# Experts and combination of a decoder layer: signals per tile, loads issued in the experts' block, one group on three engines

## The edit

The second layer's sums go to two banks in turn, with a signal for each tile; VectorE scales a tile and GpSimd stores it as soon as its own signal has come, and from the third tile TensorE waits until the tile two before has been scaled. The loads of the result rows are issued at the end of the experts' block, on two queues, into memory that the attention's output held; the hidden layer lies there too. The combination is one group of sixteen tiles: GpSimd adds three batches and VectorE the fourth, statistics are taken batch by batch, and the norm is applied by VectorE (two tiles of each batch), ScalarE (one, in two steps) and GpSimd (one).

```diff
@@ expert_stage
-        ps_y = m.pb("ps_y", [P, 2, T])
+        ps_y = [m.pb(f"ps_y{k}", [P, T])[:].rearrange("p (n d) -> p n d", d=D) for k in range(2)]
-        y_done = Count(m.sem("y_done_e"), 1, 2)
+        y_done = Count(m.sem("y_done_e"), ST, 2)
 # sync
-                y_done.before(sp, e, 1, 2)
+                y_done.before(sp, e, ST, 2)
                 load_weights(sp, I, C, e, s)
+            sp.wait_ge(sent, 16 * ST * E)
+            load_results(sp, C, 0)
 # gpsimd
-                y_out.now(pool, e, ST + 1)
-                pool.sem_inc(held, 1)
                 for t in range(ST):
+                    y_out.now(pool, e, t + 2)
+                    pool.sem_inc(held, 1)
                     pool.indirect_dma_start(C["yrows"], bass.IndirectOffsetOnAxis(ap=to[s][:, t:t + 1], axis=0),
 # tensor
                 for t in range(ST):
+                    if t > 1:
+                        y_out.now(pe, e, t)
                     for c in range(FC):
                         if t == 0:
                             act_done.now(pe, e, c + 1)
-                        ins = pe.matmul(ps_y[:, t // NT, (t % NT) * P:(t % NT) * P + P], hT[:, c, t * P:(t + 1) * P],
+                        ins = pe.matmul(ps_y[t % 2][:, t // 2, :], hT[:, c, t * P:(t + 1) * P],
                                         wp[s][:, c, :], start=(c == 0), stop=(c == FC - 1))
-                y_done.done(ins)
+                    y_done.done(ins)
 # scalar
+            act.wait_ge(sent, 16 * ST * E)
+            load_results(act, C, 1)
 # vector
-                y_done.now(dve, e, 1)
                 y_kept.before(dve, e, 1, 2)
 ...
                 for t in range(ST):
-                    y_out.done(dve.tensor_scalar(ye[s][:, t, :], ps_y[:, t // NT, (t % NT) * P:(t % NT) * P + P],
-                                                 xe[s][:, t, D:D + 1], None, ALU.mult))
+                    y_done.now(dve, e, t + 1)
+                    y_out.done(dve.tensor_scalar(ye[s][:, t, :], ps_y[t % 2][:, t // 2, :], xe[s][:, t, D:D + 1], None, ALU.mult))
@@ combine_stage
-    GROUPS = 2
+    ON_DVE, ON_ACT = 2, 1
 # sync
             for b in range(B):
-                z_done.now(sp, b // BG, NT * (b % BG + 1))
+                for k, n in enumerate((ON_DVE, ON_ACT, NT - ON_DVE - ON_ACT)):
+                    sp.wait_ge(z_done[k], n * (b + 1))
 # gpsimd
+            for b in range(B - 1):
+                pool.wait_ge(C["got_in"][b], 32)
+                pool.tensor_tensor(both[:, batch(b), :], got[0][:, batch(b), :], got[1][:, batch(b), :], ALU.add).then_inc(both_done, 1)
+            step.now(pool, 0, norm_steps(TILES) + 1)
+            for b in range(B):
+                for t in range(b * NT + ON_DVE + ON_ACT, (b + 1) * NT):
+                    pool.tensor_scalar(z[:, t, :], y[:, t, :], norm.mv[:, t, 0:1], norm.root[:, t:t + 1],
+                                       ALU.subtract, ALU.mult).then_inc(z_done[2], 1)
 # scalar
+            act.activation(warm[:], C["ident"][:, 0:1], ACT.Identity)
+            step.now(act, 0, norm_steps(TILES) + 1)
+            for b in range(B):
+                for k, t in enumerate(range(b * NT + ON_DVE, b * NT + ON_DVE + ON_ACT), b * ON_ACT):
+                    act.activation(both[:, t, :], y[:, t, :], ACT.Identity, bias=neg[:, t:t + 1]).then_inc(shifted, 1)
+                    act.wait_ge(shifted, k + 1)
+                    act.activation(z[:, t, :], both[:, t, :], ACT.Identity, scale=norm.root[:, t:t + 1]).then_inc(z_done[1], 1)
 # vector
+            for b in range(B):
+                if b < B - 1:
                     dve.wait_ge(both_done, b + 1)
+                else:
+                    dve.wait_ge(C["got_in"][b], 32)
+                    y_done.done(dve.tensor_tensor(both[:, batch(b), :], got[0][:, batch(b), :], got[1][:, batch(b), :], ALU.add))
+                    y_done.now(dve, 0, b + 1)
+                y_done.done(dve.tensor_tensor(y[:, batch(b), :], both[:, batch(b), :], C["rows"][:, 0, batch(b), 0:D], ALU.add))
+                y_done.now(dve, 0, b + 1 if b < B - 1 else b + 2)
+                norm.tile_stats(dve, step, rows[batch(b)], b * NT)
+            norm.aggregate(dve, 0, step, held, rows)
+            step.done(dve.tensor_scalar(neg[:], norm.mv[:, :, 0], -1.0, None, ALU.mult))
+            norm.roots(dve, 0, step)
+            for b in range(B):
+                for t in range(b * NT, b * NT + ON_DVE):
+                    dve.tensor_scalar(z[:, t, :], rows[t], norm.mv[:, t, 0:1], norm.root[:, t:t + 1],
+                                      ALU.subtract, ALU.mult).then_inc(z_done[0], 1)
```

More of the change, by code:

```diff
@@ L8 @@
+import math
 from contextlib import ExitStack
@@ L273, in moments, with tile_stats, aggregate @@
     def moments(self, dve, i, step, held, tiles):
-        for k, t in enumerate(tiles):
+        self.tile_stats(dve, step, tiles)
+        self.aggregate(dve, i, step, held, tiles)
+    def tile_stats(self, dve, step, tiles, first=0):
+        for k, t in enumerate(tiles, first):
             step.done(dve.bn_stats(self.stats[0:t.shape[0], k, :], t))
+    def aggregate(self, dve, i, step, held, tiles):
         step.own(dve, i, held)
@@ L1705, in load_weights, with result_tiles, load_results @@
     eng.dma_start(C["wp"][s][:], I["c_proj"][bass.ds(e, 1)].rearrange("e (c p) d -> p (e c) d", p=P)).then_inc(C["we_in"][s], 16)
+def result_tiles(C, k):
+    n = TILES * D // T
+    return C["oall"][:, k * n:(k + 1) * n, :].rearrange("p a n -> p (a n)").rearrange("p (t d) -> p t d", d=D)
+def load_results(eng, C, k):
+    for b in range(B):
+        eng.dma_start(result_tiles(C, k)[:, b * NT:(b + 1) * NT, :],
+                      C["yrows"][(k * B + b) * T:(k * B + b + 1) * T, :].rearrange("(n p) d -> p n d", p=P)
+                      ).then_inc(C["got_in"][b], 16)
 def expert_stage(nc, I, C):
@@ L1714, in expert_stage @@
         xeT = [m.sb(f"xeT{s}", [P, CAP]) for s in range(2)]
-        hT = m.sb("hT", [P, FC, CAP])
+        hT = C["oall"][:, 5 * TILES * D // T:5 * TILES * D // T + FC * CAP // T, :].rearrange("p a n -> p (a n)").rearrange("p (c n) -> p c n", c=FC)
         ye = [m.sb(f"ye{s}", [P, ST, D]) for s in range(2)]
@@ L1814, in expert @@
                     if c == 0:
-                        y_done.before(act, e, 1)
+                        y_done.before(act, e, ST)
                     act_done.done(act.activation(hT[:, c, :].rearrange("p (k n) -> p k n", k=2), ps_h[c % 2][:, :, 0:N2], ACT.Gelu))
             turns(act, expert)
+            act.wait_ge(sent, 16 * ST * E)
+            load_results(act, C, 1)
         @block.vector
@@ L1845, in combine_stage @@
 def combine_stage(nc, C, out):
-    GROUPS = 2
-    BG, TG = B // GROUPS, TILES // GROUPS
+    ON_DVE, ON_ACT = 2, 1
     with ExitStack() as ctx:
         m = Mem(nc, ctx)
[L1851 to L1856, removed]
+        got, (both, y, z) = [result_tiles(C, k) for k in range(2)], [result_tiles(C, k) for k in range(2, 5)]
+        norm = Norm(m, "x3", TILES)
+        neg = m.sb("neg_mean", [P, TILES])
+        warm = m.sb("warm", [P, 1])
@@ L1857, in combine_stage, with batch @@
         both_done = m.sem("both_done")
-        y_done = Count(m.sem("yf_done"), BG)
-        step = Count(m.sem("stepf"), norm_steps(TG))
+        y_done = Count(m.sem("yf_done"), B + 1)
+        step = Count(m.sem("stepf"), norm_steps(TILES) + 1)
         held = m.sem("heldf")
-        z_done = Count(m.sem("z_done"), TG)
+        z_done = [m.sem(f"z_done{k}") for k in range(3)]
+        shifted = m.sem("shifted")
         stored = m.sem("storedf")
         block = ctx.enter_context(nc.Block())
[L1865 to L1869, removed]
+        def batch(b):
+            return slice(b * NT, (b + 1) * NT)
@@ L1871, in _ @@
         @block.sync
         def _(sp):
-            load(sp, 0)
             for b in range(B):
-                z_done.now(sp, b // BG, NT * (b % BG + 1))
-                sp.dma_start(out[b].rearrange("(n p) d -> p n d", p=P), z[:, b * NT:(b + 1) * NT, :]).then_inc(stored, 16)
+                for k, n in enumerate((ON_DVE, ON_ACT, NT - ON_DVE - ON_ACT)):
+                    sp.wait_ge(z_done[k], n * (b + 1))
+                sp.dma_start(out[b].rearrange("(n p) d -> p n d", p=P), z[:, batch(b), :]).then_inc(stored, 16)
@@ L1877, in _ @@
             sp.wait_ge(stored, 16 * B)
+        @block.gpsimd
+        def _(pool):
+            for b in range(B - 1):
[6 more added lines that the diff above has]
+                                       ALU.subtract, ALU.mult).then_inc(z_done[2], 1)
@@ L1879, in _ @@
         @block.scalar
         def _(act):
-            load(act, 1)
-        @block.gpsimd
-        def _(pool):
+            act.activation(warm[:], C["ident"][:, 0:1], ACT.Identity)
+            step.now(act, 0, norm_steps(TILES) + 1)
             for b in range(B):
-                pool.wait_ge(loaded[b], 32)
-                tiles = slice(b * NT, (b + 1) * NT)
```

(16 more changed lines are left out.)

## The computation

```python
# x: 4 x 512 x 128; 8 experts, top 2, cap = 640 rows an expert
...
exp_batches = jnp.einsum('tec,td->ecd', sec_mask, xt)
h = jax.nn.gelu(jnp.einsum('ecd,edf->ecf', exp_batches, c_fc), approximate=False)
exp_out = jnp.einsum('ecf,efd->ecd', h, c_proj)
out = cb_weight.reshape(T, N_EXP * cap) @ exp_out.reshape(N_EXP * cap, d)
...
x = _layernorm(x + _L0_ffn_ref(x, L0_ffn_w_g, L0_ffn_c_fc, L0_ffn_c_proj), axis=-1)
```

## The kernel as it stood

| | |
|---|---|
| time, median of 3 (lowest to highest) | 974.57 us (974.55 to 975.36) |
| profiled execution, its own time | 973.08 us |
| its span | 971.3 us |
| mean granted clock of TensorE, share of full speed | 0.94 |
| busy: TensorE / VectorE / ScalarE / GpSimd | 827.4 / 640.9 / 456.0 / 519.0 us |
| 8 second layers begin, in us from the span's start | 856.39 (first) to 926.95 (last) |
| combination, from its loads to the end | 945.30 to 971.3 |

### One profiled run, no edit

How to read it: one execution, slowest core, us unless ns; L and a number is a source line. 1 busy time by engine, 2 the same in 40 slices (tenths; PEclk the granted TensorE clock), 3 DMA queues, 4 the chain that set the end, 5 groups by cost and what they waited for, 6 DMA issues and landing times. The chain is left out here.

```text
span 971.3 us, 16518 instructions
## 1 busy us (share of the span) xinstructions
PE 827.4 (85%) x5488; PEld 503.2 (52%) x5488; DVE 640.9 (66%) x1078; ACT 456.0 (47%) x629; POOL 519.0 (53%) x360
## 2 busy tenths in 40 slices
PE   3768898986699999999999999999999985199930
PEld 3545565654455555555555555655565343077830
DVE  1666878776468878887888788878888457112216
ACT  1454566553446564656565555555565322033210
POOL 4121222110277777777787778686868607525432
PEclk9988999997899999999999999999999997599975
DMA  6990231213601110111011100111010011214304
GB/s 203 259 209 2 58 98 48 77 48 98 191 1 55 55 54 6 48 54 54 17 37 54 54 29 25 54 54 37 17 54 32 1 45 51 65 50 131 97 27 125
DMA packets 78394, 64.89 MB, mean 67 GB/s; under 512 B 5138, under 2 KB 66506, under 8 KB 78232
## 3 DMA queue, kind: packets, MB, share of 16 engines
q1 hardware_dynamic: 72632, 57.28, 20.6%
q0 software_dynamic: 3040, 6.11, 2.0%
q10 hardware_dynamic: 2688, 1.05, 0.5%
HBM read 35.59 MB, written 28.33 MB: 66 GB/s over the span
## 5 line engine op out<-in xcount | busy, mean ns | idle before, releaser
L1217 POOL TENSOR_TENSOR psum<-psum,probsx 128x1024 f32<-128x1024 f32 (+1 forms) x128 | 313.5, 2449 | 11.1
L395 DVE TENSOR_REDUCE halves<-mx 128x2 f32<-128x668 f32 x256 | 212.5, 851 | 72.3 <-PE mx L361 69.3
L1347 ACT ACTIVATE probsx<-sc 128x1024 f32<-128x1024 f32 x192 | 196.1, 1024 | 64.7 <-PE sc L1272 55.6
L1292 PE MATMUL sc<-probsx,v 128*64 128x512 f32 x640 | 154.7, 604 | 2.1 <-ACT probsx L1347 1.1
L1217 POOL TENSOR_TENSOR psum<-probsx 128x1024 f32<-128x1024 f32 x32 | 76.8, 2398 | 110.8 <-ACT probsx L1347 110.8
L1385 DVE RECIPROCAL rdenx<-denx 128x512 f32<-128x512 f32 x32 | 107.3, 3353 | 28.5 <-ACT denx L1357 28.5
L509 POOL TENSOR_SCALAR_AFFINE_SELECT probs<-probs 128x256 f32<-128x256 f32 x64 | 25.4, 410 | 138.7 <-ACT probs L888 138.7
L361 PE MATMUL mx<-ks,qs 64*128 64x334 f32 x512 | 83.7, 341 | 7.4 <-ACTq L237 7.4
L1292 PEld LDWEIGHTS sc<-probsx,v 128*64 128x64 f32 x640 | 39.2, 136 | 94.9 <-issue 69.6
L1266 PE MATMUL sc<-qs,ks 64*128 64x512 f32 x384 | 86.2, 442 | 0.4 <-ACT probsx L1347 0.4
L1270 PE MATMUL sc<-qs,ks 64*128 64x512 f32 x384 | 76.9, 392 | 0.0
(11 more groups left out here) (232 smaller groups left out, 1424.2 us busy)
## 6 DMA issues: line engine op xcount, KB each, us to landing
v<-vals SPq DMA_DIRECT2D x32, 384.0 KB, 3.4
vals<-vout SPq DMA_DIRECT2D x20, 512.0 KB, 3.3
w<-wpair SPq DMA_DIRECT2D x30, 256.0 KB, 4.0
xslots<-empty SPq DMA_DIRECT2D x16, 325.0 KB, 9.3
xe<-xslots SPq DMA_DIRECT2D x8, 325.0 KB, 3.2
yrows<-zero SPq DMA_DIRECT2D x4, 512.0 KB, 5.7
vals<-zero SPq DMA_DIRECT2D x4, 512.0 KB, 6.7
wf<-in_L_ffn_c_fc SPq DMA_DIRECT2D x8, 256.0 KB
```

Of the source, the lines that this page charges most:

```text
L395: self.maxed.done(dve.tensor_reduce(self.halves[:, k, t, :], self.mx[k][:, :, 0:HALF], AX_X, ALU.max, negate=True))
L1217: summed.done(pool.tensor_tensor(psum[s][rows, :, :], probs[rows, :, 0, :] if c == 1 else psum[s][rows, :, :], probs[rows, :, c, :], ALU.add))
L1292: last = pe.matmul(o_ps[head[h], :], v[s][:, c, head[h]], probs[:, h, c, :], start=(c == 0), stop=(c == FULL - 1))
L1347: expd.done(act.activation(probs[rows, :, c, :], sc[c % 2][rows, :, :], ACT.Exp, scale=CROSS_SCALE))
```

## Forecast, written ahead of the run

Bounds: TensorE's waits for rows in the experts' block, and the serial path after the last expert. Gains 3.5 + 4 + 2.5 + 2 = 12 us give 962.5 us, 8 times in 10 between 957 and 968.

## Measured

New time over old: 0.9861, so faster.

The changed kernel takes 960.68 us (median of four runs, 960.06 to 961.08), beside 974.56 us of the kernel before (972.34 to 975.36): 13.9 us less. The ratio is 0.9861, 95% interval 0.9844 to 0.9878. The profiled execution took 960.5 us and its span is 958.7 us, against 971.3 us. The mean granted clock of TensorE is the same (0.942 and 0.94; 1.00 in the experts' stretch of both traces).

A forecast was written before the change was run, and what follows sets the result against it.

The forecast's parts named there:

- All four parts of the forecast: Gains: earlier rows for the experts 3.5 us, earlier last stores 4, result loads inside the experts' block 2.5, one combination group 2.
- three terms: Last expert's stores beginning 4 us sooner, result loads inside the experts' block 2.5 us, one group in the combination net 2 us.
- the fourth: Experts' block: rows asked for about 1.1 us earlier, removing some 3.5 of TensorE's 4.1 us of waits.
- Rows of the next experts: Experts' block: scaling overlaps the matmuls, rows are asked for about 1.1 us earlier; 3.5 of 4.1 us of waits go.
- The last stores: Last expert: stores begin 7.4 us after their matmuls begin, could after some 2.4; 4 of the 5 us counted.
- Loads inside the block: Last store's issue to result loads, 4.9 us: loads issued inside the block skip the end of block, 2.5 us (estimate, half).
- One group: Combination: removes the second pass, 4.3 us of summed rows waiting for VectorE; some given back, net 2 us, an estimate.
- the three costs that were named: Combination, given back by one group: doubled aggregation, one sum moved to VectorE, four stores at the end instead of two.
- The strongest way to end slower: Experts' block: GpSimd stores 0.85 us apart, not 0.30, make 11.4 us per expert; about 979 us; slower in all 0.04.

## Afterwards

### Why the prediction was right

Forecast were 962.5 us and a gain of 12 us, in a range of 957 to 968; measured were 960.68 us and 13.9. The stretch from the first expert's second layer to the end, all that the change shortens, fell from 114.91 to 101.19 us, by 13.7. The main cause of the outcome is the signal for each tile of the second layer: with VectorE and GpSimd made to wait for all five tiles again, and all else of the change kept, the kernel took 968.02 us, and this stretch 108.29 us instead of 101.19. Second is the issue of the result loads inside the experts' block: with the loads back in the combination's block the kernel took 963.97 us (stretch 104.59). Third is the one group: with two groups back it took 963.77 us (stretch 103.79). The three parts give 7.1 + 3.4 + 2.6 = 13.1 us of the 13.7, so by the stretches they hardly overlap. All four parts of the forecast were there, each by the mechanism that it named. That the sum came so near is in part luck: three terms were too small, and the fourth came out near its size only because a loss that was not foreseen took back what it was too small by.

Point by point:

- Rows of the next experts would be asked for 1.1 us earlier, and of TensorE's 4.1 us of waiting for them 3.5 would go. Their load starts 1.2 us earlier and all the waits went, but the experts' pace, from the first expert's second layer to the last one's, became only 2.93 us shorter (70.56 to 67.63). Two things hide in this number. The waits were worth more than 4.1 us: with four of them back, 1.4 us in the profile, the pace was 2.29 us longer. And part was given back: in the changed kernel ScalarE's load of the GELU table, 1.28 us, stands behind the wait for the first layer's first chunk, so in two experts TensorE waits for it. With the order of ScalarE's two waits swapped, the pace was 65.35 us: 5.2 us gained in all, 2.28 of them lost in the changed kernel. The forecast had neither the size nor the loss, and the two nearly cancel.
- The last stores would begin 4 of a possible 5 us sooner. They began 4.67 us sooner (2.69 us after the second layer's start instead of 7.36). The allowance of 1 us for GpSimd's previous batch and for a wait and an increment per store was nearly all unneeded: stores follow one another at 1.27 us as before, 0.30 of it idle. Ahead of the last expert's first store GpSimd had been idle 3.10 us, until VectorE's scaled tile.
- Loads inside the block would save half of the 4.9 us between the last store and the loads, 2.5. The mechanism was right and the size was off: 3.63 us went. With the loads back in the new block, and the stores spread as now, the time from the last store to the loads was 4.93 us again. What is left without that, 1.29 us, is the landing; 3.64 us are the end of the block and the start of the next. This is the term that was mis-sized most: 1.13 us over its forecast, with the stores 0.67 over theirs and the combination 0.5, while the pace stayed 0.57 under its own. Together that is the 1.7 us by which the stretch gained more than the 12 forecast.
- One group would remove 4.3 us of waiting and give back 2.3. The application of the norm began 4.1 us earlier after the loads and 1.6 were given back at the end: 2.5 in all. Of the three costs that were named the four output stores account for this 1.6: their 1.05 MB keep the DMA engines busy for some 3.7 us at the end, two stores 2.2 us before, and in both kernels this begins some 2.0 us after the application. The doubled aggregation and the sum moved to VectorE lie ahead of the application, inside the 4.1.
- The strongest way to end slower was that GpSimd would pace the experts, with 1.8 us from store to store and 11.4 us for each expert. It did not happen: each store now waits for a signal of its own, and still the distance from store to store is 1.27 us, as before.

### What to carry to other kernels

A chain of layer, scaling and store that is signalled once for several tiles pays at both ends: the last one's tail, and every transfer that is released by its buffers; look at both when weighing a finer signal. The end of a block was a cost of its own here, 3.6 us: measure the distance from the last landing to the next block's first instruction, and issue the next stage's loads ahead of it when their data is ready. When a change touches the waits ahead of a function in a loop, look at where its table load has come to stand; the order in which two waits are written can put it on the path or off it.

### What the runs showed of the hardware

The end of one block and the start of the next took 3.6 us here: result loads start 4.93 us after the end of the last store's issue when they are issued in the new block, and 1.29 us when they are issued in the old one. That was more than expected; what in it takes the time the runs do not show.

The table of GELU was loaded three times for the eight experts, once in each of the loop's turns and not in the two experts behind the loop, though ScalarE ran nothing but GELU from the first load to the last expert. The Trainium skill, "ScalarE activation tables: per-element evaluation and per-set limits", section "Table sets in the compiler and the runtime", says that the back end places the loads per block; the traces agree as far as the load in the loop's body comes again in each turn, and the two experts behind the loop have none of their own. The duration is 1.28 us each time. The Trainium skill, "ScalarE: Activation LUTs", section "What ACT_TABLE_LOAD costs", gives about 1.28 us for the load and about 1.38 us for a drain, for a switch to a different set. The trace agrees with the first figure; the second and third loads bring the same table again, and they show no drain on the path: behind the wait a load lengthens the distance between second layers from 9.39 to 10.68 us, and ahead of the wait from 9.32 to 9.60.

On GpSimd one 128x128 tile of the norm (subtract and multiply) takes 3.29 / 4 = 0.82 us, on VectorE 2.31 / 8 = 0.29 us in the same stretch; so with a quarter of the tiles its last one ends 1.05 us after VectorE's (955.59 and 954.54). That a smaller share for GpSimd would end the kernel sooner is not shown, since the output stores already fill the DMA engines by then. The Trainium skill, "GPSIMD Engine Reference", section "4.1 Engine selection", calls one-input elementwise work on GpSimd roughly line-rate beside VectorE; this trace shows it 2.8 times as long, for one tensor and two operands per partition.
